# Reordering one slot of a fused cross-attention and FFN kernel on every engine

## The edit

Only the order of the pieces within a slot changes; no piece is added or removed. On TensorE the second duo's scores, and the FFN tile's transposes with the rows' transposes, move behind `out_proj(s, 2)`; `probs_T(s, 0)` stands ahead of the tile's transposes; the second duo's transposes and the first duo's value products move from behind `project(s, 0)` to behind `project(s, 1)`; the second duo's value products move from behind `project(s, 1)` to behind `project(s, 3)`. In the last slot with attention, which has no projections, the first value products come ahead of the second transposes. ScalarE, VectorE and GpSimd get lists to match: `rotate(s, 1)` now precedes the second duo's low split, `out_lo(s, 2)` and `out_lo(s, 3)` come behind `rotate(s, 3)`, and GpSimd does `rope_sum(s, 1)` ahead of `split_lo(s, 5)` and `rope_sum(s, 3)` ahead of `split_lo(s, 8)`.

```diff
--- before.py
+++ after.py
@@ -449,16 +449,16 @@
                     nc.gpsimd.memset(scores[:, :, :], MASKED).then_inc(fill_ok, 1)
                 if s.proj:
                     rope_sum(s, 0)
+                    rope_sum(s, 1)
                     split_lo(s, 5)
                     split_lo(s, 6)
-                    rope_sum(s, 1)
                     split_lo(s, 7)
                     rope_sum(s, 2)
                 if s.ffn:
                     xs_lo_split(f[0], in_slot)
                 if s.proj:
+                    rope_sum(s, 3)
                     split_lo(s, 8)
-                    rope_sum(s, 3)
                     split_lo(s, 9)
                     rope_sum(s, 4)
                 if s.ffn:
@@ -603,38 +603,36 @@
 
             def slot(s):
                 t, f, residual = jobs_of(s)
-                if s.attn:
-                    v_in_rows(s)
                 if s.proj and not s.first_proj:
                     split_hi(s, 0)
                     split_hi(s, 1)
+                if s.attn:
+                    v_in_rows(s)
+                if s.proj:
+                    split_hi(s, 2)
                 if s.intake:
                     c_split(*t)
                 if s.attn:
                     exp_duo(s, 0)
-                if s.proj:
-                    split_hi(s, 2)
                 if s.intake:
                     rope_tables(*t)
                 if s.ffn:
                     f_transposed(f[0], in_slot)
                 if s.attn:
                     exp_duo(s, 1)
+                    pT_hi_split(s, 0)
                 if s.intake:
                     x_split(*t)
-                if s.attn:
-                    pT_hi_split(s, 0)
                 if s.ffn:
                     router_exp(f[0], in_slot)
-                if s.attn:
-                    pT_hi_split(s, 1)
+                if s.proj:
+                    split_hi(s, 3)
+                    split_hi(s, 4)
                 if s.number == SLOTS:
                     for n in range(HG):
                         split_hi(s, n)
-                if s.proj:
-                    split_hi(s, 3)
-                    split_hi(s, 4)
-                if s.attn:
+                if s.attn:
+                    pT_hi_split(s, 1)
                     out_hi(s, 0)
                     out_hi(s, 1)
                 if s.ffn:
@@ -642,15 +640,15 @@
                 if s.proj:
                     split_hi(s, 5)
                     split_hi(s, 6)
-                if s.attn:
-                    out_hi(s, 2)
-                    out_hi(s, 3)
-                if s.proj:
                     split_hi(s, 7)
                 if s.first_proj:
                     ffn_constants()
                 if s.ffn:
                     xs_split(f[0], in_slot)
+                if s.attn:
+                    out_hi(s, 2)
+                    out_hi(s, 3)
+                if s.ffn:
                     out_scales(f[0], in_slot)
                 if s.proj:
                     split_hi(s, 8)
@@ -852,56 +850,52 @@
                     add_out(s, 0)
                 if s.attn:
                     v_lo_split(s)
+                    soft_a(s, 0)
                 if s.intake:
+                    c_lo_split(*t)
                     x_norm(t[0])
-                    c_lo_split(*t)
-                if s.attn:
-                    soft_a(s, 0)
                 if s.ffn:
                     f_norm(*f, in_slot)
                 if s.wo:
                     add_out(s, 1)
+                    add_out(s, 2)
                 if s.attn:
                     soft_b(s, 0)
+                    soft_a(s, 1)
                 if s.wo:
-                    add_out(s, 2)
-                if s.attn:
-                    soft_a(s, 1)
+                    add_out(s, 3)
+                if s.ffn:
+                    router_max(f[0], in_slot)
+                if s.attn:
+                    soft_b(s, 1)
+                    pT_lo_split(s, 0)
                 if s.intake:
                     x_lo_split(*t)
-                if s.wo:
-                    add_out(s, 3)
-                if s.attn:
-                    pT_lo_split(s, 0)
-                if s.ffn:
-                    router_max(f[0], in_slot)
-                if s.attn:
-                    soft_b(s, 1)
                 if s.ffn:
                     routing(f[0], in_slot)
                 if s.first_proj:
                     ffn_constants()
                 if s.proj:
                     rotate(s, 0)
+                    rotate(s, 1)
                 if s.attn:
                     pT_lo_split(s, 1)
+                if s.ffn:
+                    route_lo(f[0], in_slot)
+                if s.attn:
                     out_lo(s, 0)
                     out_lo(s, 1)
                 if s.proj:
-                    rotate(s, 1)
-                if s.ffn:
-                    route_lo(f[0], in_slot)
+                    rotate(s, 2)
+                if s.ffn:
+                    scale_in(f[0], in_slot)
+                if s.first_proj:
+                    scales_lo()
+                if s.proj:
+                    rotate(s, 3)
                 if s.attn:
                     out_lo(s, 2)
                     out_lo(s, 3)
-                if s.ffn:
-                    scale_in(f[0], in_slot)
-                if s.proj:
-                    rotate(s, 2)
-                if s.first_proj:
-                    scales_lo()
-                if s.proj:
-                    rotate(s, 3)
                 if s.ffn:
                     finish(f[0], in_slot)
                 if s.proj:
@@ -1168,33 +1162,32 @@
                     t_context(t)
                 if s.wo:
                     out_proj(s, 1)
+                    out_proj(s, 2)
+                if s.attn:
+                    scores_of(s, 1)
                 if s.intake:
                     t_rows(t)
                 if s.ffn:
                     t_f(f, in_slot)
                 if s.wo:
-                    out_proj(s, 2)
-                if s.attn:
-                    scores_of(s, 1)
+                    out_proj(s, 3)
+                if s.attn:
+                    probs_T(s, 0)
                 if s.intake:
                     t_x(t)
-                if s.wo:
-                    out_proj(s, 3)
-                if s.attn:
-                    probs_T(s, 0)
                 if s.ffn:
                     t_logits(f, in_slot)
                 if s.proj:
                     project(s, 0)
-                if s.attn:
+                    project(s, 1)
+                if s.ffn:
+                    t_route(f, in_slot)
+                if s.attn and s.proj:
                     probs_T(s, 1)
                     values(s, 0)
-                if s.proj:
-                    project(s, 1)
-                if s.ffn:
-                    t_route(f, in_slot)
-                if s.attn:
-                    values(s, 1)
+                elif s.attn:
+                    values(s, 0)
+                    probs_T(s, 1)
                 if s.proj:
                     project(s, 2)
                 if s.first_proj:
@@ -1205,6 +1198,8 @@
                     project(s, 3)
                 if s.ffn:
                     t_out_scales(f, in_slot)
+                if s.attn:
+                    values(s, 1)
                 if s.proj:
                     project(s, 4)
                 if s.ffn:
```

More of the change, by code:

```diff
@@ L863, in slot @@
                     add_out(s, 1)
+                    add_out(s, 2)
                 if s.attn:
                     soft_b(s, 0)
-                if s.wo:
-                    add_out(s, 2)
-                if s.attn:
                     soft_a(s, 1)
-                if s.intake:
-                    x_lo_split(*t)
                 if s.wo:
                     add_out(s, 3)
-                if s.attn:
-                    pT_lo_split(s, 0)
                 if s.ffn:
@@ L879, in slot @@
                     soft_b(s, 1)
+                    pT_lo_split(s, 0)
+                if s.intake:
+                    x_lo_split(*t)
                 if s.ffn:
@@ L890, in slot @@
                 if s.proj:
-                    rotate(s, 1)
-                if s.ffn:
-                    route_lo(f[0], in_slot)
-                if s.attn:
-                    out_lo(s, 2)
-                    out_lo(s, 3)
+                    rotate(s, 2)
                 if s.ffn:
                     scale_in(f[0], in_slot)
-                if s.proj:
-                    rotate(s, 2)
                 if s.first_proj:
@@ L904, in slot @@
                     rotate(s, 3)
+                if s.attn:
+                    out_lo(s, 2)
+                    out_lo(s, 3)
                 if s.ffn:
@@ L1175, in slot @@
                 if s.wo:
-                    out_proj(s, 2)
-                if s.attn:
-                    scores_of(s, 1)
-                if s.intake:
-                    t_x(t)
-                if s.wo:
                     out_proj(s, 3)
@@ L1184, in slot @@
```

(6 more changed lines are left out.)

## The program it belongs to

```python
# x, ctx: (32, 64, 512) f32; H=32 query heads, KVH=8, D=128; pos and mask per batch
def attn(query, ctx):
    q = (query @ Wq).reshape(nb, q_len, H, D).transpose(0, 2, 1, 3)
    k = (ctx @ Wk).reshape(nb, q_len, KVH, D).transpose(0, 2, 1, 3)
    v = (ctx @ Wv).reshape(nb, q_len, KVH, D).transpose(0, 2, 1, 3)
    q = q * cos + _rotate_half(q) * sin
    k = k * cos + _rotate_half(k) * sin
    k, v = jnp.repeat(k, GROUPS, axis=1), jnp.repeat(v, GROUPS, axis=1)
    scores = jnp.einsum('bhqd,bhkd->bhqk', q, k) / jnp.sqrt(jnp.float32(D))
    scores = jnp.where(mask == 0, jnp.float32(-1000000000.0), scores)
    a = jax.nn.softmax(scores, axis=-1)
    return jnp.einsum('bhqk,bhkd->bhqd', a, v).transpose(0, 2, 1, 3).reshape(nb, q_len, H * D) @ Wo
def ffn(x):
    xf = x.reshape(-1, H)
    routing = jax.nn.softmax(xf @ gate_w.T, axis=1)          # 8 experts
    return xf * (routing @ in_channel_scale) @ sign(weight).T * (routing @ out_channel_scale) + bias
x = x + attn(_layernorm(x), ctx)
x = x + ffn(_layernorm(x))
```

## Where the time went without the edit

| | |
|---|---|
| median of 3 runs | 1307.17 us (1306.85 to 1307.28) |
| profiled execution, its own time | 1309.06 us |
| its span in the trace | 1307.2 us |
| mean granted TensorE clock | 0.978 |
| PE busy | 1192.8 us, 91% |
| DVE, ACT, POOL busy | 842.7, 554.0, 722.0 us (64, 42, 55%) |
| chain that ended last, by engine | PE 66%, DVE 15%, ACT 7%, issue 7%, POOL 2% |
| DMA queues' share of 16 engines, largest | 25.0% |

### One profiled run, no edit

How to read it: one execution, slowest core, us unless ns; L and a number is a source line. 1 busy time by engine, 2 the same in 40 slices (tenths; PEclk the granted TensorE clock), 3 DMA queues, 4 the chain that set the end, 5 groups by cost and what they waited for, 6 DMA issues and landing times.

```text
span 1307.2 us, 23826 instructions
## 1 busy us (share of the span) xinstructions
PE 1192.8 (91%) x7636; PEld 957.9 (73%) x7636; DVE 842.7 (64%) x1367; ACT 554.0 (42%) x1768; POOL 722.0 (55%) x593
## 2 busy tenths in 40 slices
PE   5799999999999999998999999999999999999977
PEld 4577777777777777776777777777777777777755
DVE  6667666666676666666666666656666666666644
ACT  3344444444434444443444444444444354344422
POOL 4566654554665554655455665545565655565424
PEclk8799999999999999999999999999999999999977
DMA  8233332222322222332322322323222222232100
GB/s 212 66 101 101 92 95 77 80 76 75 110 82 73 72 80 64 115 95 86 87 63 65 97 75 77 96 62 101 81 82 80 66 72 64 72 89 73 57 1 33
DMA packets 136924, 106.04 MB, mean 81 GB/s; under 512 B 12776, under 2 KB 111080, under 8 KB 136864
## 3 DMA queue, kind: packets, MB, share of 16 engines
q1 hardware_dynamic: 131488, 94.78, 25.0%
q10 hardware_dynamic: 4608, 8.39, 1.9%
q0 software_dynamic: 768, 2.10, 0.5%
HBM read 101.05 MB, written 4.19 MB: 81 GB/s over the span
## 4 chain that ended last, share of the span: by engine, by line
PE 66%; DVE 15%; ACT 7%; issue 7%; POOL 2%; ACTq 1%; DMA 1%; SPq 1%; DVEq 1%; POOLq 0%
PE chunk L1001 18%; PE chunk L1003 16%; PE chunk L1002 16%; ACT probs L529 5%; PE o_ps L1073 5%; PE sc_ps L1048 4%; PE tr_ps L990 3%; DVE scores L724 2%; DVE oT_lo L707 2%; DVE neg_max L729 1%; DVE acc L714 1%; DVE f_tile L813 1%; PE aux L1151 1%; DVE swp L773 1%; POOL y L430 1%
## 5 line engine op out<-in xcount | busy, mean ns | idle before, releaser
L396 POOL TENSOR_TENSOR w_lo<-raw,w_hi 128x512 fp32r<-128x512 f32 x192 | 256.6, 1343 | 473.1 <-ACT w_hi L495 472.6
L773 DVE TENSOR_TENSOR swp<-chunk,sinT 64x512 f32<-64x512 f32 x320 | 220.3, 689 | 42.6 <-PE chunk L1003 37.5
L529 ACT ACTIVATE probs<-scores,neg_max 128x64 f32<-128x64 f32 x512 | 171.0, 335 | 149.6 <-DVE neg_max L729 149.6
L1001 PE MATMUL chunk<-wo_hi,oT_hi 128*128 128x512 f32 x512 | 210.2, 411 | 1.8 <-issue 1.8
L1001 PE MATMUL chunk<-xT_hi,w_hi 128*128 128x512 f32 (+1 forms) x512 | 208.2, 407 | 0.2 <-DVE kT L775 0.2
L1003 PE MATMUL chunk<-wo_hi,oT_lo 128*128 128x512 f32 x512 | 201.6, 394 | 0.0
L1002 PE MATMUL chunk<-wo_lo,oT_hi 128*128 128x512 f32 x512 | 201.1, 393 | 0.0
L1002 PE MATMUL chunk<-xT_lo,w_hi 128*128 128x512 f32 (+1 forms) x512 | 200.9, 392 | 0.0
L1003 PE MATMUL chunk<-xT_hi,w_lo 128*128 128x512 f32 (+1 forms) x512 | 200.3, 391 | 0.0
L403 POOL TENSOR_TENSOR qT<-qT,swp 128x512 f32<-128x512 f32 x128 | 165.9, 1296 | 46.8 <-DVE qT L775 46.8
L396 POOL TENSOR_TENSOR wo_lo<-raw,wo_hi 128x512 fp32r<-128x512 f32 x132 | 170.2, 1290 | 20.6 <-ACT wo_hi L495 20.6
(11 more groups left out here) (266 smaller groups left out, 2005.2 us busy)
## 6 DMA issues: line engine op xcount, KB each, us to landing
raw<-in_L_xattn_Wo SPq DMA_DIRECT2D x132, 256.0 KB, 2.6
raw<-in_L_xattn_Wq SPq DMA_DIRECT2D x128, 256.0 KB, 2.7
raw<-in_L_xattn_Wk SPq DMA_DIRECT2D x32, 256.0 KB
raw<-in_L_xattn_Wv SPq DMA_DIRECT2D x32, 256.0 KB
acc<-in_x ACTq DMA_DIRECT2D x16, 256.0 KB, 2.8
c_tile<-in_ctx SPq DMA_DIRECT2D x12, 256.0 KB, 3.0
x_tile<-in_x SPq DMA_DIRECT2D x12, 256.0 KB, 3.5
result<-y ACTq DMA_DIRECT2D x12, 256.0 KB, 2.1
```

The source lines that it names most:

```text
L396: nc.gpsimd.tensor_tensor(lo, raw[:, n % RING, :], hi.bitcast(F32), ALU.subtract).then_inc(wsplit_lo, 1)
L529: last = nc.scalar.activation(probs[:, d, bass.ts(k, S)], scores[:, 2 * d + k // 4, bass.ts(k % 4, S)], ACT.Exp, bias=neg_max[:, d, k:k + ...
L773: last = nc.vector.tensor_tensor(swp[to, k, :], bank[of, :], sinT[to, here], ALU.mult)
L1001: nc.tensor.matmul(bank, a_hi, b_hi, start=i == 0, stop=False)
```

## On the chip

The kernel now needs 6.8% less time.

The kernel with the new order took 1218.13 us (1216.9 to 1218.92, 4 runs) against 1307.22 us; the ratio is 0.9318, 95% interval 0.9302 to 0.9334. The span of the profiled execution went from 1307.2 to 1216.2 us; that execution of the kernel before took 1309.06 us, 1.8 us above the median, so the span shrank by 91.0 us where the median did by 89.1 us.

What follows compares the result with a forecast made beforehand. TensorE was taken as the bound, losing 78.8 us to three waits on VectorE; 1307.2 - 78.8 gave 1229 us, with some 6 us of restarts offset by new small waits; 8 times in 10 between 1219 and 1249 us.

Steps and rivals of the forecast that it cites:

- three waits of TensorE on VectorE, 78.8 us: TensorE at value products (38.3 us), transposes of probabilities (28.6) and FFN tile's transposes (11.9): nearly all 78.8 us should go.
- lost overlap at restarts (6 us): On TensorE after each wait: some 0.1 us of lost overlap, over 64 waits some 6 us more to gain.
- new small waits (6 us): Mostly in FFN slots, where input scaling now follows a rotation: about as much as the restarts' 6 us comes back.
- The third: TensorE's FFN tile transposes: one group and the second scores ahead cover about 1 us each, 11.9 us over 12 times.
- the sum around the 78.8 us: Whole kernel: 1307.2 - 78.8 gives 1229 us, with some 6 us of restarts and about as much in new waits cancelling.
- group of about 3.0 us: One independent matmul group on TensorE, read from the slot shown: up to 683.38 from 679.22, less 1.14 us idle.
- One more group covers the 1.66 us: TensorE's second transposes, idle 1.66 us in the slot shown: one more group of about 3.0 us ahead covers it.
- Two more groups cover the 1.14 us, though VectorE does a rotation first: TensorE's second value products: projections 2 and 3, over 5 us, cover 1.14 us despite VectorE's rotation of about 2 us.
- The rival on GpSimd: Last low split of Wo, 0.37 us ahead before: 3 us late in 31 slots gives about 1321 us; slower 0.05.

## Afterwards

### Why the prediction was right in its mechanism and too low in its gain

**What was forecast.** 1229 us, 1219 to 1249: three waits of TensorE on VectorE, 78.8 us, would go because independent matmul groups (12 matmuls of a projection or an output each) now stand ahead of them. They are 38.3 us at the value products of a slot's second half, 28.6 us at the transposes of its second probabilities, and 11.9 us at the transposes of the FFN tile. The forecast also said that lost overlap at restarts (6 us) and new small waits (6 us) would cancel. Measured: 1218.13 us, 0.9 us under the range.

**The main cause is the one named.** In 30 of the 32 slots with attention, 59 waits of 65.7 us in all went to zero, and that stretch became 82.0 us shorter. TensorE has the same 7636 matmuls in both; it only no longer stands still between them. Two of the three waits were also taken apart by experiments (below). The third, 11.9 us at the transposes of the FFN tile, had none of its own, but the traces settle it. In 9 of the 12 FFN slots the tile is ready 0.7 to 0.8 us later than before (6.76 us into the slot at the latest, against 6.03 before); its transposes now start at 8.36 us at the latest, where before they waited until 6.08. So it is their new place that covers the wait.

**The step that failed is the sum around the 78.8 us.** The forecast let all of it go, added 6 us for restarts, took 6 us off for new small waits, and counted nothing else:

- *The 6 us of small new waits did not come.* In those 30 slots TensorE's named idle time after the change is 0.26 us, all told, and none of it in an FFN slot, where they were forecast.
- *The clock of TensorE was put at nothing, and is worth about 7 us.* In the kernel before, the granted clock fell twice within the 30 slots, to 0.57 from 216 to 220 us and to 0.62 from 618 to 622 us, and each time some eight matmuls in a row were started about 0.43 us apart instead of 0.23, about 3.1 us in all. After the change it is 1.00 in each of these slots. At the start, 23 matmuls of the groups were slowed so before the change and 8 after; behind the middle slots 9 and 3. At 0.2 us each that is another 4.2 us. What TensorE did before the first fall:

```profile
214.54 0.66 PE L990 MATMUL tr_ps<-ident,probs 128*128 128x128 f32 x4 [1.63 <-DVE probs L739]
...
216.51 0.63 PE L1002 MATMUL chunk<-xT_lo,w_hi 128*128 128x512 f32 x1
216.94 0.63 PE L1003 MATMUL chunk<-xT_hi,w_lo 128*128 128x512 f32 x1
```

  The second fall began 0.8 us after the end of a wait of 1.81 us. But after eleven other waits of 1.6 us or more in these slots the clock stayed at 1.00, so it is not shown that the waits cause the falls.
- *A restart was taken as 0.1 us and is about 0.14.* A matmul of 512 columns is shown as 0.39 us long though the next can start 0.23 us after it, and a wait is named only from that shown end. Ahead of the second transposes, 0.16 us of each wait therefore has no name, first before and then after the change:

```profile
675.68 0.39 PE L1003 MATMUL chunk<-cT_hi,w_lo 128*128 x1
677.73 0.66 PE L990 MATMUL tr_ps<-ident,probs 128*128 128x128 f32 x4 [1.66 <-DVE probs L739]
```
```profile
627.05 0.40 PE L997 MATMUL chunk<-xT_hi,w_lo 128*128 x1
627.29 0.60 PE L984 MATMUL tr_ps<-ident,probs 128*128 128x128 f32 x4
```

  Ahead of the second value products it is 0.07 us, as these start 0.32 us after the last matmul even unhindered. In the six slots with neither tile intake nor FFN work, 12 waits went and 1.65 us beyond them, 0.14 us each. For 59 waits that makes 8 us, an estimate: what is left over for each is 0.07 us in FFN slots and some 0.2 us in slots with tile intake, where the order of the small pieces changed too.
- *9.2 of the 78.8 us could not go.* The first and the last attention slot have no group of another head to put ahead; the first still waits 3.2 us, the last 2.9 and 3.1 us. The forecast counted them as gone.
- *Other small waits were not in the sum.* In the 30 slots, those on ScalarE, on instruction issue and on the split of a context tile fell from 4.0 to 0.3 us; at the two ends others grew by 1.1 us.

So 69.6 us of the three waits, 8 us of restarts, 7 us of clock and 2.6 us of other waits make some 87 of the 91 us of the span; the rest has no name. That the forecast was only 11 us high owes something to luck: the 9.2 us that stayed offset much of what it had left out. Its group of about 3.0 us was read with a part of the restart in it (a group takes 2.78 to 2.84 us), which changed nothing.

**"One more group covers the 1.66 us" was right and incomplete.** The wait for the second probabilities had two cures in the change, and either is enough. With only the order on VectorE and ScalarE changed (scaling of the second probabilities ahead of two low splits and of the tile's split), and TensorE's list as before, the kernel took 1282.4 us instead of 1307.5, and the waits at the second transposes went from 28.6 to 5.9 us, all of it in the first and the last slot. With this order taken out of the full change, it took 1219.3 us, the same as with it. In a slot with tile intake, VectorE's scaling of these probabilities ended 17.33 us into the slot before the change and ends 14.46 us into it now.

**"Two more groups cover the 1.14 us, though VectorE does a rotation first" was right, but a group alone is worth less than nothing.** With the second value products moved one group later in TensorE's list and nothing else touched, their wait went (38.3 to 5.2 us), and the kernel became slower, 1329.1 us. VectorE's old list has the output low splits ahead of rotations 2 and 3; it stood idle for 1.67 us ahead of them, and projection 5 then waited 1.24 us for rotation 3. The change moves those value products back by two groups and these splits behind rotation 3 with them, and neither wait is left; no run moved these splits alone. The forecast counted VectorE's rotation only as a delay.

**The rival on GpSimd was the right place to look.** The last low split of Wo stands behind a rotary sum that waits for the fourth projection; if late by 3 us, the gain would be eaten, and I judged it a little early. It comes earlier in the slot, but the group behind it does too: it ends 0.27 us ahead of the next slot's first output group, where it was 0.37 us before the change. Timeline of GpSimd, then of TensorE, after the change:

```profile
638.10 2.54 POOL L396 TENSOR_TENSOR wo_lo<-raw,wo_hi 128x512 fp32r<-128x512 f32 x2
```
```profile
640.91 0.40 PE L995 MATMUL chunk<-wo_hi,oT_hi 128*128 128x512 f32 x1
```

638.10 + 2.54 is 640.64. One step back in TensorE's list uses this room up: with the second transposes and the first value products one group earlier in the new kernel, the next output group waited 0.5 us for the split, and the kernel took 1251.2 us; with GpSimd's old list in that same variant the named waits on the split went, and it took 1240.9 us. With the second value products one group earlier, the wait for the split was 0.8 to 0.9 us, and the kernel took 1246.4 us. The forecast gave no reason for the exact places on TensorE beyond covering the waits; the runs show that they also decide when GpSimd's chain gets its data.

Every engine here runs its list in order, which is what lets a piece that waits hold up ready ones: in the variant that took 1329 us, VectorE was idle for 1.67 us at the output splits while projection 2, which its next rotation needs, had ended before those value products began. The Trainium skill, PSUM — Partial Sum Buffer, section Engine vs sequencer instructions, says that the queues of ScalarE, VectorE and GpSimd are strict FIFO, and that TensorE's matmuls start and complete in program order. The traces agree in the starts: there, too, nothing ready overtook the piece that waited.

### What to carry to other kernels

When the busiest engine has a short wait in every round of a software pipeline, put independent work ahead of it, but move the other engines' pieces along: a piece moved later on TensorE makes its followers late, and where they stand in front of pieces that TensorE needs sooner, the wait comes back elsewhere and larger (1329 us here, against 1218 with the lists matched). Before moving anything on the busiest engine, ask whether the producer's own list has the wanted result behind work that nobody waits for: that alone gave 25 us. Count a removed wait with its restart, 0.1 to 0.2 us here, ask whether the clock dips in the kernel before, and name the slack of the next chain in line; it was 0.27 us.

### What the runs showed of the hardware

- The granted clock was higher at both ends with the same pieces in another order. Busy time in two windows of 20 us, before and then after the change; the last three columns are granted clock, DMA share and GB/s:

```profile
40.00:60.00 20.00, 11.37 (x89) 8.89 (x90) 9.75 (x14) 7.16 (x31) 11.32 (x9) 0.72 0.26 78
1240.00:1260.00 20.00, 11.65 (x90) 9.24 (x88) 7.87 (x13) 8.52 (x34) 5.41 (x5) 0.76 0.00 1
```
```profile
40.00:60.00 20.00, 12.78 (x105) 9.86 (x105) 10.28 (x15) 8.36 (x38) 12.65 (x10) 0.91 0.38 107
1149.00:1169.00 20.00, 14.15 (x128) 11.12 (x126) 10.43 (x17) 10.26 (x41) 5.27 (x5) 0.91 0.01 2
```

  A mean of 0.72 is a mix of the two levels, 2.4 GHz and 1.2 GHz. The two windows hold the long waits of the first and of the last attention slot. Within slots 2 to 31 the clock fell twice in the kernel before and once in the variant that took 1329 us, and in none of the six other traces. Why is not shown.

- VectorE's normalization of a 128x512 f32 tile with two scalars per row (`tensor_scalar`, SBUF to SBUF) takes 0.54 us or up to 1.54 us. It is short where GpSimd does nothing beside it and long where GpSimd is in a subtraction. Before the change, one FFN slot has on VectorE and on GpSimd:

```profile
465.91 1.36 DVE L813 TENSOR_SCALAR f_tile<-acc,f_mv,f_rstd 128x512 f32 x1
```
```profile
464.48 2.51 POOL L396 TENSOR_TENSOR w_lo<-raw,w_hi 128x512 fp32r<-128x512 f32 x2 [2.45 <-ACT w_hi L495]
```

  GpSimd's ends at 466.99 and VectorE's 0.28 us later; in the kernel after, one that began at 434.97 beside a GpSimd operation ending at 435.83 ended at 436.11, again 0.28 us later. The median of the 12 tile normalizations of x went from 1.53 to 0.54 us by the new order, a part of the fall of VectorE's busy time (842.7 to 823.0 us). Whether the long ones held up anything in the slots with tile intake was not tested. In the FFN slots they did before the change: the normalization took 1.35 to 1.41 us and ended some 0.05 us ahead of the transposes that waited for it in 12 slots, so at 0.54 us about 8 of these 11.9 us would not have been there (an estimate). Now it takes 1.11 to 1.15 us in 9 of the 12 slots and ends at least 1.6 us ahead of the transposes, where it costs nothing. The Trainium skill, SBUF — State Buffer, section Who interferes with whom, has it that this operation can take the port pair that VectorE shares with GpSimd, and that the one that comes second is then fully blocked until the other is done; the ends agree with a block that lifts, not with a slowdown in proportion.
